# Attention score tiles rebuilt as two heads by 64 keys, with the three split products stacked in one contraction

**Profile.** How to read it: one execution, slowest core, us unless ns; L and a number is a source line. 1 busy time by engine, 2 the same in 40 slices (tenths; PEclk the granted TensorE clock), 3 DMA queues, 4 the chain that set the end, 5 groups by cost and what they waited for, 6 DMA issues and landing times. The chain is left out here.

```text
span 538.8 us, 11726 instructions
## 1 busy us (share of the span) xinstructions
PE 468.6 (87%) x4244; PEld 399.8 (74%) x4244; DVE 379.5 (70%) x948; ACT 283.7 (53%) x574; POOL 236.6 (44%) x262
## 2 busy tenths in 40 slices
PE   2878997699997999999876989969998899999693
PEld 1555675588777877778765878759998899998582
DVE  2769886878876778768667658867654368864775
ACT  3546664366663757646384455725665465653130
POOL 6224543715432341502245767001775067714773
PEclk9978998989998999999998998979999899999797
DMA  8431202400109410095002226312996588956443
GB/s 234 173 118 64 79 2 94 190 1 1 55 1 328 158 48 2 16 363 196 3 1 98 100 88 214 101 39 89 285 294 219 174 250 286 275 174 249 136 145 130
DMA packets 48188, 73.72 MB, mean 137 GB/s; under 512 B 6300, under 2 KB 35461, under 8 KB 47365
## 3 DMA queue, kind: packets, MB, share of 16 engines
q1 hardware_dynamic: 41989, 56.18, 31.4%
q0 software_dynamic: 6144, 16.79, 9.5%
HBM read 35.61 MB, written 37.34 MB: 135 GB/s over the span
## 5 line engine op out<-in xcount | busy, mean ns | idle before, releaser
L1670 POOL DMA_INDIRECT raw<-outs_by_slot,region x64 | 62.5, 977 | 53.6 <-DMA outs_by_slot<-yp 34.4
L748 POOL TENSOR_TENSOR p_lo<-pf,p_hi 128x512 bf16<-128x512 f32 (+1 forms) x24 | 28.8, 1201 | 100.9 <-ACT pf L972 100.9
L966 ACT ACTIVATE p_hi<-ps_sc 128x512 f16<-128x512 f32 (+1 forms) x80 | 48.4, 605 | 45.6 <-PE ps_sc L1361 45.6
L2077 PE MATMUL ps_g<-wt,xt_hi 128*128 x320 | 69.4, 300 | 0.3 <-DVE xt_lo L1886 0.3
L1093 DVE TENSOR_REDUCE mx<-ps_mx 128x6 f32<-128x462 f32 (+1 forms) x96 | 53.2, 576 | 15.7 <-PE ps_mx L1330 15.7
L748 DVE TENSOR_TENSOR p_lo<-pf,p_hi 128x512 bf16<-128x512 f32 (+1 forms) x56 | 45.0, 804 | 19.1 <-ACT pf L972 18.3
L2077 PEld LDWEIGHTS ps_g<-wt,xt_hi 128*128 128x128 f32 x320 | 54.3, 197 | 1.0 <-issue 1.0
L972 ACT ACTIVATE pf<-ps_sc 128x512 f32<-128x512 f32 (+1 forms) x80 | 48.5, 606 | 1.4 <-POOL p_lo L748 1.4
L1330 PE MATMUL ps_mx<-kmax,q_hi 128*128 128x308 f32 (+2 forms) x128 | 47.8, 435 | 0.0
L2077 PE MATMUL ps_g<-wt,xt_lo 128*128 x160 | 46.2, 289 | 0.0
L1886 DVE TENSOR_TENSOR xt_lo<-ps_r,xt_hi 128x512 fp32r<-128x512 f32 x40 | 27.6, 690 | 22.3 <-ACT xt_hi L1681 22.1
(11 more groups left out here) (234 smaller groups left out, 1453.3 us busy)
## 6 DMA issues: line engine op xcount, KB each, us to landing
rows_by_slot<-raw SPq DMA_DIRECT2D x2, 5120.0 KB, 20.4
region<-rows_by_slot SPq DMA_DIRECT2D x40, 256.0 KB, 3.9
outs_by_slot<-yp SPq DMA_DIRECT2D x40, 256.0 KB, 3.4
x_res<-x_d SPq DMA_DIRECT2D x8, 512.0 KB, 3.4
k_blocks<-region SPq DMA_DIRECT2D x3, 1232.0 KB, 4.4
kcur<-k_blocks SPq DMA_DIRECT2D x3, 1232.0 KB, 6.5
out_d<-x_res SPq DMA_DIRECT2D x7, 512.0 KB, 4.3
kmax<-k_blocks SPq DMA_DIRECT2D x3, 616.0 KB, 3.7
```

The costliest lines, as they stand in the source:

```text
L748: engine.tensor_tensor(p_lo[0:rows, j], pf[0:rows, j % NPF], p_hi[0:rows, j], ALU.subtract).then_inc(done, 1)
L966: nc.scalar.activation(p_hi[0:rows, j], ps_sc[j % 2][0:rows], ACT.Exp)
L1670: nc.gpsimd.indirect_dma_start(yg[:, t % GRING, k], None, ys[c], bass.IndirectOffsetOnAxis(ap=routing.posi[c][:, at, k:k + 1], axis=0)).th ...
L2077: last = mm_(ps_g[b][:, t * 2 * DE:(t + 1) * 2 * DE], x[:, b, t, k], wt[:, bass.ds(e, 1), w + k].rearrange("p o d -> p (o d)"), start=(j = ...
```

**Starting point.**

| what | before |
|---|---|
| time, median of 3 runs (lowest to highest) | 541.8 us (537.65 to 542.09) |
| the profiled execution, its span | 540.61 us, 538.8 us |
| mean granted TensorE clock | 0.949 |
| busy: TensorE, VectorE, ScalarE, GpSimd | 468.6, 379.5, 283.7, 236.6 us |
| 100 to 220 us, busy of 120: TensorE, VectorE, ScalarE | 112.0, 93.6, 70.3 us |
| loads of the keys of batches 1, 2, 3, each issued as the step before them has filled its last score tile | 97.15, 161.59, 227.01 us |
| zero filling, issue to landing, each of two | 20.4 us for 5,120 KB |

**Task.**

```python
q = layernorm(x) @ wq + bq;  k = ctx @ wk + bk;  v = ctx @ wv + bv        # 16 heads of 16
scores = einsum('bhsd,bhtd->bhst', q, k) / sqrt(16)                       # t: 77 keys
attn = softmax(where(mask, -inf, scores))
x = x + einsum('bhst,bhtd->bhsd', attn, v) @ wo + bo
x = x + shared(layernorm(x)) + top2_of_8_experts(layernorm(x))
```

**Change tried.** Tiles 0 to 3 of a group now hold two heads by 64 keys each; tile 4 holds the last 13 keys of all eight heads (104 rows). For tiles 0 to 3 the three split products are one product over 96 rows: 32 rows of key high, low and high again (`kpair`) against query high, high and low (`qpair`). These rows change partitions, and transfers issued on the SyncE queue move them: three for each tile of queries (32 rows of 2 KB), three for each tile of keys and batch (in runs of 256 bytes). Tile 4 keeps its three products, from keys that GpSimd copies (`krest`). The value products of tile 4 now span eight heads of 17 columns. The zero filling is cut into eight pieces, issued after the fifth and the tenth tile of steps 2 to 5. The DRAM stores of keys stand in the same queue. `FULL` is 64, `REST` 13, `NP` 4, `NJ` 5, `HR` 32, `NPIECE` 4.

```diff
-NHMAX = max(n for _, n in TILE_HEADS)
+FULL = P // 2
+REST = KEYS - FULL
+NP = HC // 2
+NJ = NP + 1
+RB = HC * REST
+TILE_HEADS = [(2 * j, 2) for j in range(NP)] + [(0, HC)]
+BLOCK_AT = [2 * j for j in range(NP)] + [HC]
+NBLOCK = 2 * HC
+HR = 2 * HD
...
-        kcur = sb("kcur", [P, 2, C, HK], F32R)
+        kpair = sb("kpair", [3 * HR, C, NP, P], F32R)
+        krest = sb("krest", [P, B, 2, C, RB], F32R)
+        qpair = sb("qpair", [3 * HR, NP, GT], F32R)
...
+        STORE_AT = {(0, 3): 1, (1, 4): 2, (2, 0): 3}
+        CLEAR_AT = {(2 + i // 2, 4 + 5 * (i % 2)): divmod(i, NPIECE) for i in range(2 * NPIECE)}
...
-            def load_kcur(b):
-
-                sp.wait_ge(sc_filled, C * NJ * 2 * b)
-                sp.dma_start(f32(kcur[:]).rearrange("p h c n -> p (h c n)"), kscr[b]).then_inc(kcur_in, 16)
-
-            store(1)
-            load_kmax(1)
-            store(2)
-            load_kcur(1)
-            store(3)
-            def clear_slots(i):
-
-                rows = xs[i].rearrange("(p n r) d -> p n (r d)", p=P, r=2)
-                sp.dma_start(rows, both.zero.unsqueeze(1).to_broadcast([P, SLOTS[i] // 2, 2 * D])).then_inc(both.xs_zeroed, 16)
-
-            sp.wait_ge(routing.consts_set, routing.CONSTS)
-            sp.dma_start(routing.tri_f, a["c_tri"]).then_inc(routing.tri_in, 16)
-            sp.wait_ge(both.zero_ready, 1)
-            for b in range(2, B):
-                load_kmax(b)
-                load_kcur(b)
-                clear_slots(b - 2)
-            sp.wait_ge(both.xs_zeroed, 32)
-            for n in range(NRAW):
-                load_network(sp, a, both, n)
+            def load_kpair(b, c, j):
+
+                src = f32(kb_part[:]) if b == 0 else kscr[b].rearrange("p (s c n) -> p s c n", s=2, c=C)
+                src = src.rearrange("p s c (h k) -> p s c h k", h=HC)[HR * j:HR * (j + 1), :, c, 2 * j:2 * j + 2, 0:FULL]
+                for r, part in enumerate((0, 1, 0)):
+                    sp.dma_start(f32(kpair[HR * r:HR * (r + 1), c, j]).rearrange("p (h k) -> p h k", h=2), src[:, part]
+                                 ).then_inc(kpair_in, 16)
+
+            def load_qpair(g, c, j):
+
+                sp.wait_ge(q_hi_ready, C * g + c + 1)
+                sp.wait_ge(q_lo_ready, C * g + c + 1)
+                for r, q in enumerate((q_hi, q_hi, q_lo)):
+                    sp.dma_start(f32(qpair[HR * r:HR * (r + 1), j]), f32(q[HR * j:HR * (j + 1), g % 2, c])
+                                 ).then_inc(qpair_in[j], 16)
+
+            def clear_slots(i, part):
+
+                n = SLOTS[i] // 2 // NPIECE
+                rows = xs[i].rearrange("(p n r) d -> p n (r d)", p=P, r=2)[:, part * n:(part + 1) * n]
+                sp.dma_start(rows, both.zero.unsqueeze(1).to_broadcast([P, n, 2 * D])).then_inc(both.xs_zeroed, 16)
+
+            sp.wait_ge(kb_hi_done, 1)
+            sp.wait_ge(kb0_lo_done, 1)
+            for j in range(NP):
+                for c in range(C):
+                    load_kpair(0, c, j)
+            for j in range(NP):
+                load_qpair(0, 0, j)
+            for g in range(NG):
+                for n in range(C * NJ):
+                    c, j = divmod(n, NJ)
+                    if j < NP and g + c < NG:
+                        sp.wait_ge(sc_filled, C * NJ * g + n + 1)
+                        load_qpair(g + c, 1 - c, j)
+                    if j < NP and g % 2 and g + 1 < NG:
+                        load_kpair(g // 2 + 1, c, j)
+                    if (g, n) in STORE_AT:
+                        store(STORE_AT[g, n])
+                    if (g, n) in CLEAR_AT:
+                        if CLEAR_AT[g, n] == (0, 0):
+                            sp.wait_ge(both.zero_ready, 1)
+                        sp.wait_ge(sc_filled, C * NJ * g + n + 1)
+                        clear_slots(*CLEAR_AT[g, n])
+                    if (g, n) == (3, 4):
+                        sp.wait_ge(routing.consts_set, routing.CONSTS)
+                        sp.dma_start(routing.tri_f, a["c_tri"]).then_inc(routing.tri_in, 16)
+                    if (g, n) == (6, 4):
+                        sp.wait_ge(both.xs_zeroed, 16 * 2 * NPIECE)
+                        for network in range(NRAW):
+                            load_network(sp, a, both, network)
+                if g % 2 == 0 and g + 2 < NG:
+                    load_kmax(g // 2 + 1)
...
+            def keep_rest(b):
+
+                g_.tensor_copy(krest[:, b].rearrange("p s c (h k) -> p (s c) h k", h=HC),
+                               f32(kb_part[:]).rearrange("p s c (h k) -> p (s c) h k", h=HC)[:, :, :, FULL:]
+                               ).then_inc(krest_ready, 1)
...
-                    pe.wait_ge(kb_hi_done, 1)
+                    pe.wait_ge(kb_hi_done, 2)
...
                 mm_(dst, sel_r[:, c, at], rhs_mm[:, u], start=True, stop=False)
-                mm_(dst, kcur[:, 0, c, at], q_hi[:, u, c], start=False, stop=False)
-                mm_(dst, kcur[:, 1, c, at], q_hi[:, u, c], start=False, stop=False)
-                mm_(dst, kcur[:, 0, c, at], q_lo[:, u, c], start=False, stop=True).then_inc(sc_filled, 1)
+                if j < NP:
+                    pe.wait_ge(qpair_in[j], 48 * (C * g + c + 1))
+                    mm_(dst, kpair[:, c, j], qpair[:, j], start=False, stop=True).then_inc(sc_filled, 1)
+                    return
+                hi, lo = krest[:, g // 2, 0, c], krest[:, g // 2, 1, c]
+                mm_(dst, hi, q_hi[:, u, c], start=False, stop=False)
+                mm_(dst, lo, q_hi[:, u, c], start=False, stop=False)
+                mm_(dst, hi, q_lo[:, u, c], start=False, stop=True).then_inc(sc_filled, 1)
...
-                                   held[0:rows, c, j, 0:nh, part, :],
+                                   held[0:rows, c, BLOCK_AT[j]:BLOCK_AT[j] + nh, part, :],
...
-                if not (g < 2):
-                    pe.wait_ge(kcur_in, (g // 2) * 16)
-                else:
-                    pe.wait_ge(kb0_lo_done, 1)
+                pe.wait_ge(krest_ready, g // 2 + 1)
+                pe.wait_ge(kpair_in, (g // 2 + 1) * 48 * C * NP)
...
+                if b:
+                    act.wait_ge(krest_ready, b)
+                if b == 1:
+                    act.wait_ge(kpair_in, 48 * C * NP)
                 src = kb[:].rearrange("p c h k -> p c (h k)")
+                copy(kb_part[:, 0], src).then_inc(kb_hi_done, 1)
                 if b == 0:
```

More of the change, by code:

```diff
@@ L29 @@
 HK = HC * KEYS
-NJ = (HK + P - 1) // P
 VW = HD + 1
@@ L36 @@
 UNITS = [(0, 6), (6, 12), (12, 16)]
-TILE_HEADS = [(P * j // KEYS, min(P * (j + 1) - 1, HK - 1) // KEYS - P * j // KEYS + 1) for j in range(NJ)]
-NHMAX = max(n for _, n in TILE_HEADS)
+FULL = P // 2
[7 more added lines that the diff above has]
+HR = 2 * HD
+assert REST <= FULL and RB <= P
 def constants():
     f = np.arange(NJ * P)
-    head, key = f // KEYS, f % KEYS
-    live = f < HK
+    paired = f < NP * P
+    at = f - NP * P
+    head = np.where(paired, f // FULL, at // REST)
+    key = np.where(paired, f % FULL, FULL + at % REST)
+    live = f < NP * P + RB
     sel = np.zeros((P, C, NJ * P), np.float32)
@@ L51, in constants @@
         sel[MROW + HEADS + head[live] + c * HC, c, f[live]] = -1.0
-    vmask = np.zeros((P, NJ, NHMAX), np.float32)
+    vmask = np.zeros((P, NBLOCK), np.float32)
     for j, (h0, n) in enumerate(TILE_HEADS):
@@ L55, in constants @@
             rows = f[(f // P == j) & live & (head == h0 + h)]
-            vmask[rows % P, j, h] = 1.0
+            vmask[rows % P, BLOCK_AT[j] + h] = 1.0
     ksel = np.zeros((P, HC), np.float32)
     ksel[np.arange(P), np.arange(P) // HD] = 1.0 / np.sqrt(HD)
-    return {"c_sel": sel.reshape(P, -1), "c_vmask": vmask.reshape(P, -1), "c_ksel": ksel,
+    return {"c_sel": sel.reshape(P, -1), "c_vmask": vmask, "c_ksel": ksel,
             "c_ident": np.eye(P, dtype=np.float32), "c_tri": np.triu(np.ones((P, P), np.float32), 1)}
@@ L101, in __call__ @@
         return ap.rearrange(f"p ({' '.join(names)}) -> p {' '.join(names)}", **dict(zip(names[1:], shape[2:])))
+NPIECE = 4
 REGION = 9350
-SPARE = 2304
+SPARE = (B - 1) * C * NBLOCK * 3 * VW // 2
 class Both:
@@ L286, in scatter @@
             pool.wait_ge(self.pos_ready, c + 1)
-            pool.wait_ge(self.both.xs_zeroed, 32)
+            pool.wait_ge(self.both.xs_zeroed, 16 * 2 * NPIECE)
         pool.wait_ge(self.rows_ready, t + 1)
@@ L575, in attention @@
         bo = sb("bo", [P, D])
-        xn = sb("xn", [P, TG, D])
         kmax = sb("kmax", [P, C, HK], F32R)
@@ L588, in attention @@
         nmr = sb("nmr", [P, TG])
-        vmask = sb("vmask", [P, NJ, NHMAX])
+        vmask = sb("vmask", [P, NBLOCK])
         ksel = sb("ksel", [P, HC])
@@ L594, in attention @@
         w_lo = sb("w_lo", [P, 2, C, D], F32R)
-        vcur = sb("vcur", [P, C, NJ, NHMAX, 3, VW], BF16)
-        vb = Carve(both.spare)([P, B - 1, C, NJ, NHMAX, 3 * VW], BF16).rearrange("p b c j h (k v) -> p b c j h k v", v=VW)
```

(45 more changed lines are left out.)

**After the run.** Run time went up by 1.8%.

The kernel after the change takes 552.61 us (median of 4 runs, 550.38 to 559.12), the kernel before 541.94 us (4 runs, 537.65 to 542.89). The ratio is 1.0177, 95% interval 1.0119 to 1.0236: slower, and outside the range of the prediction. Runs that lie more than 1.5% above the fastest of their kernel are left out of the ratios and means given here (552.61 us is a median over all four runs, 551.9 us the mean of the three that count), while the medians are over all runs. The profiled run took 550.64 us with a span of 548.8 us, 10.0 us more than before.

A forecast was written before the change was run, and what follows sets the result against it. The prediction took TensorE to set the pace in attention: 541.8 us less 29 for score products, plus 11 for value products, 7 for the start and 2 for stalls, gave 533; VectorE made it 534 us, range 521 to 550.

The forecast's parts named there:

- 7 + 2: Feed costs booked: 7 us for the later first score tile, 2 us for small stalls in three odd steps.
- 29 - 11 = 18: Attention tiles: 29 us of TensorE score products saved, less 11 us more for wider value products.
- Small stalls in three odd steps, perhaps 2 us: Odd steps: 48 transfers at 0.47 us, 23 us of issuing within about 30 us; stalls cost perhaps 2 us.
- 24 key and three query transfers, some 12 us; book 7 us: Attention start: issuing them on SP after 34 us moves the first score tile from 39.9 to 48-49 us; 7 us booked.
- The rival named for a slower kernel, 555 us: Transfers queue behind zero filling; seven later steps each lose 3 us: 555 us. Slower by over 1%: chance 0.22.
- 29 us less, nearly all on the path: Score tiles: two of four products dropped in 64 of 80, 128 x 0.23 = 29 us less TensorE work.
- VectorE at 83% busy: Attention stage: VectorE, 16.66 of 20 us busy, takes back a little more, moving the forecast from 533 to 534 us.
- 11 us for the wider value products: Fifth tile's value products, 136 columns: about 0.06 us instead of 26 ns, forty a step, 1.4 us more each step.
- 541.8 - 29 + 11 + 7 + 2: Whole kernel: earlier time less score products, plus wider value products, later start and odd-step stalls, giving 533 us.

**Why the prediction was wrong.**

The forecast was 534 us; the kernel took 552.6. The main cause of the measured outcome is the issuing of the feed in one queue, the many small transfers that bring keys and queries to the paired tiles (two heads by 64 keys). It puts 12.3 us of idle TensorE ahead of the first score tile and 5.0 and 5.2 us, each followed by some 5 us at half clock, ahead of steps 4 and 6. With all these transfers left out (the score products then lack keys and queries) the kernel took 533.1 us (mean of the two lowest of four runs; the median of all is 537.4), 0.981 of before with an interval of 0.974 to 0.988. So the feed cost 19 to 20 us where the forecast had booked 7 + 2. The gain in the tiles was off by about as much: 8 to 10 us where 29 - 11 = 18 had been booked.

- **"Small stalls in three odd steps, perhaps 2 us" is the step that failed most.** The forecast laid 48 transfers of 0.47 us, 23 us of issuing, beside a step of about 30 us and saw room. The count was right. The queue needed 32.5 us for them in step 3 (148.0 to 180.5 us): 26.4 us at 0.59 and 0.51 us each, and 6 us for single issues of up to 1.9 us, zero filling, a load of constants and pauses. TensorE was done after 29.7 us. So the queue was longer than the step, and as the next step opens with a wait for all keys, it waited 5.0 us. In step 1 the queue took 31.5 us too, but that step lasts 37 us, and no wait followed. With the later key transfers merged into half as many issues, same bytes and same short runs, the two waits vanished and the kernel took 541.5 us, 0.9985 of before (0.9943 to 1.0026), against 1.0177 (1.0119 to 1.0236) after the change. That run changed the number of issues, and with it that they follow tiles 3 and 8; it did not change bytes, runs or zero filling, so those alone do not cost the time. With the later key transfers left out the kernel took 543.5 us. The openings are thus worth 8 to 11 us, and not the 15 us of waits and half clock added up: the steps around an opening were longer by 6.2 us for a wait of 5.0.

- **"24 key and three query transfers, some 12 us; book 7 us" was too small.** The issue was priced from ordinary loads at 0.43 to 0.47 us. The first key transfers took 0.64 us each, 15.4 us for the 24, and the queries 0.59 us. The first tile began at 51.1 us, not at 48 to 49, and its exponential came 11.5 us later than before, not 7. With zeros in the key tiles in place of that fill the first tile began at 37.6 us, and the time was 544.7 us (median; 540.7 us as the mean of its two lowest runs). With the fill begun 7.2 us earlier, however, the first tile came 7.2 us earlier and the kernel still took 549.9 us. So how much of the late start reaches the end time is not settled.

- **The rival named for a slower kernel, 555 us, gave the time but not the way.** It had transfers queue behind the zero filling and each later step open late. In the trace a query or key transfer lands 1.8 to 2.0 us after its issue (median), and the pieces of zero filling that closed steps 3 and 5 were issued after the last key transfer. Of the later steps only 4 and 6 opened late. That the time came near 555 us is luck. The Trainium skill, page "DMA: Bandwidth & Descriptors", section "Issuing engines are not separate DMA queues", calls the time to initiate a transfer "usually small relative to the DMA itself"; here it is 0.51 to 0.64 us against 1.8 to 2.0 us to landing, and 48 of them with what stood between filled 32.5 us of the queue. The same page, section "Anatomy of one DMA — SWDGE (gpsimd) path", gives a fixed cost of about 2 us a transfer for those that GpSimd issues. The 1.8 to 2.0 us here are of transfers that SyncE issued, and are close to it.

- **"29 us less, nearly all on the path" was mis-sized.** A paired tile did become shorter by two products, 0.46 us. But the stretch from the first to the last exponential of a step's ten tiles fell by 1.7 us in step 5 (19.4 to 17.7 us), not by the 3.2 us of the seven paired tiles in it, and over all steps by 9.8 us (160.5 to 150.7). TensorE now waits for VectorE. For the maxima it waits 5.5 us instead of 0.6 in all, 4.6 of them in steps 0 to 2. In step 5 it waits 0.47 us for the maxima and 0.36 us for `x_res`, the rows that VectorE updates, where before it did not wait; the other products between the tiles hold TensorE some 0.6 us longer, for a cause that stays open. The forecast saw VectorE at 83% busy and took one microsecond off for it. With the later keys in half as many issues and two VectorE operations a step moved to GpSimd, the stretch in step 5 fell from 17.6 to 17.0 us; the time went from 541.5 to 539.3 us, which the runs do not resolve.

- **"11 us for the wider value products" was right in price, but not in effect.** 64 ns each were measured for 60 estimated, and without its pauses the work held TensorE 10.8 us longer over the eight steps (43.1 to 53.9 us). The stretches of value products, with pauses, grew by only 3.7 us (52.3 to 56.0), since the pauses in them shrank from 9.2 to 2.1 us. In step 4 a pause of 0.66 us for VectorE went, and the stretch took 6.6 us instead of 5.9.

- **The last step took some of the gain back.** Step 7 is not set by score products: before the change too TensorE idles in it, 5.2 us (5.8 after) ahead of products of the routing of rows to experts. From its first tile to the feed-forward part it took 36.4 us instead of 34.4, at a granted clock of 0.81 instead of 0.95. Each of the six variants, the one without any transfers among them, has 35.7 to 38.8 us there, at 0.77 to 0.86, so the feed alone does not explain it. What lowers the clock was not tried.

So of the forecast sum, 541.8 - 29 + 11 + 7 + 2, the start was 4.5 us short, the later openings 6 to 9 us short, and the tiles with their value products brought 8 to 10 us less than their 18. In the profiled runs the eight steps cancelled to 0.2 us (258.3 and 258.5 us), and the late start was what was left.

**What to carry to other kernels.**

When a change buys products with transfers, count the issues of each queue and lay them on the timeline of the step, to the last one that somebody waits for; price them by issues of the same kind, since here 16 KB and 32 KB cost the same 0.5 us, and add what else stands in the queue. A transfer that can be issued only late in a step wants to be one large one. And where a second engine is busy 80% of the time, as VectorE was here, expect the first to start waiting for it, and book only a part of the gain: here about half of 18 us came.

**What the runs showed of the hardware that was not expected.**

- The time of an issue did not follow the bytes: 0.50 us for 32 KB in 128 runs of 256 bytes, 0.51 us for 16 KB in 64 runs, 0.59 us for 64 KB in rows of 2 KB, and 0.64 us for 16 KB in 64 runs out of SBUF. Single issues held the queue up to 1.9 us.
- TensorE came back from 5 us of idle time with products of 0.63 to 0.77 us for 512 columns where 0.40 us is usual, and stayed there for about 5 us; in the stretch from 182.1 to 202 us the mean granted clock was 0.86. The first two tiles took 2.5 us longer for it, and about 1 us of that was left in the length of the steps.
- Five products of 34 or 51 columns took the same 0.13 us, and five of 136 columns 0.32 us.
